# A GNN layer with a mixture of experts: groups of three blocks at a pitch of 50 slots instead of 48, begun at slot 94 instead of 112

## The chip, the cores and the metric

The kernel runs on one core of one Trainium2 chip. Its time is device microseconds of one execution. The median of three runs of the kernel before is 1458.81 us, from 1458.52 to 1459.66. The profile is of one further execution.

## The reference

`x` holds 6250 nodes of 256 features; `src` and `dst` hold 100000 edges, sorted by `dst`. A graph layer with attention comes first, then a layer with eight experts, of which each node uses two.

```python
h = jnp.einsum('ni,hid->nhd', layernorm(x), W)         # 4 heads of 64
e = einsum(h[src], a_src) + einsum(h[dst], a_dst); e = where(e > 0, e, 0.2 * e)
alpha = exp(minimum(e - segment_max(e, dst)[dst], 20.0))
out_h = segment_sum(alpha / (segment_sum(alpha)[dst] + 1e-08) * h[src], dst)
x = x + out_h.reshape(N, 256) @ W_out
t = layernorm(x); probs = softmax(t @ router_w.T); rw, re = top_k(probs, 2)
out = t                                                # combine: rw / rw.sum() at re
for e in range(8):
    out = out + combine[:, e:e+1] * (gelu(t @ w1[e] + b1[e]) @ w2[e] + b2[e])
x = x + out
```

## The kernel before

The nodes are 50 blocks of 125. A first part, which the change doesn't touch, computes `h` for all blocks, writes it to a table in memory and works out which edges go into which tile.

The second part is one long list of slots, and each engine has its own copy of it. A slot is one tile of 128 edges; a batch `it` is 16 slots, numbered `k`; there are 52 batches, 832 tiles. Every engine runs its list strictly in order, and semaphores tie the lists together.

For the edges of a batch, POOL gathers 16 tiles of table rows (L753) into one of three ring buffers. DVE and PE then hand a chain back and forth at fixed places of the batch: PE's `d_of_edges` (L1110) at k = 0, DVE's `front` at 2, PE at 3, DVE's `inside`, PE at 5, DVE's `across`, PE at 7, DVE's `whole`, PE at 9, DVE's `argument`. ScalarE (ACT) turns the result into attention weights at k = 10 (`weigh`, with the table of Exp), and DVE multiplies them into the gathered rows at k = 11 to 14 (`message`, L861). DVE builds one-hot matrices (`onehot`, L796) at k = 4, 6, 8 and 15, and PE waits for these at its places 5, 7, 9 and at the next batch's opening. In each slot PE sums one tile into its block (L1153), and ACT copies a finished sum out (L1385) and zeroes the bank (L1387).

Beside the edges run the nodes' later steps, in groups of three blocks (17 groups, the last of two). A group has a list of 48 places `s`. `experts(g, s)` computes six places for each of eight experts: the hidden layer (`hidden`, L1180), ACT's `gelu` (L1411), the output (`output`, L1226) and DVE's `accumulate` (L990). `prepare(g + 1, s)` runs in the same places for the group that comes next: `divide` at 8, the projection and `residual` at 11 to 19, `variance` at 21, POOL's `deviations` (a power that writes `rstd`, L759), `norm` (which writes `xn`, L929) at 24, the split of the transposed input at 29 and 31, the router on PE at 35, `best_two` and `differences` at 36 and 37, ACT's `router` (L1431, Exp) at 42 and DVE's `combine` (L964 to L975), which ends in the routing weights `cmb`, at 47.

`place(it)` maps a batch to a group and to its first place. Three batches are one group, so place `s` always falls on `k = s % 16`. Groups from 12 on are prepared six places later (`behind`), since their last edges come later than the plain place for `divide`. The activation tables for Exp and Gelu exclude each other; `LATE` holds three Gelus back to the place behind `weigh`. `FIRST` names the places at which PE puts a group's products ahead of the slot's edges.

The order on POOL matters here: `deviations(g + 1)` stands in the same list as the gathers for the batch three ahead.

## Time and profile before

| | before |
|---|---|
| median of 3 runs | 1458.81 us |
| profiled execution | 1463.91 us, span 1461.7 us |
| mean granted TensorE clock | 0.955 of full speed |
| PE busy | 1310.2 us, 90% |
| DVE busy | 1102.0 us, 75% |
| ACT busy | 985.4 us, 67% |
| POOL busy | 835.7 us, 57% |
| chain that ended last | PE 47%, DVE 18%, ACT 11%, POOL 8%, issue 6% |

The busy shares are over the whole span. The span has a first part of some 93 us, a stretch in which edges run with little beside them, a long stretch with edges and experts, and an end with experts alone. A row of a timeline has the start in us from the span's start, the length in us, the engine, the line, the operation with its output and inputs, and how many instructions were merged; in brackets stand the idle time ahead of it and what ended that.

### The profile page before, as it was taken

The page shows a single profiled execution, that of the slowest core. Times are in us where ns is not written, and L with a number is a line of the kernel's source. Part 1 is how long each engine was busy: PE and PEld are TensorE (multiplying, and loading weights), DVE is VectorE, ACT ScalarE, POOL GpSimd, SP SyncE. Part 2 cuts the span into 40 slices and gives each one's busy share as a digit, 9 for nine tenths or more (in the row PEclk, how much of TensorE's full clock was granted, in tenths as well). Part 3 has the DMA queues.
Part 4 walks back from the last instruction along what each step waited for, and adds up shares of the span by engine and source line. Part 5 has one row for each costly group of instructions (what it writes and reads, how often), then busy time and mean ns, then how long its engine had stood idle before and what let it go on. Part 6 is the DMA issues. An engine that isn't in the chain of part 4 may idle for free.

```text
span 1461.7 us, 24809 instructions
## 1 busy us (share of the span) xinstructions
PE 1310.2 (90%) x7177; PEld 1098.1 (75%) x7177; DVE 1102.0 (75%) x3062; ACT 985.4 (67%) x2522; POOL 835.7 (57%) x886
## 2 busy tenths in 40 slices
PE   5943776599999999999999999999999999999998
PEld 3732444488888888888888888888887878787887
DVE  6735766688888888888888888888887878888543
ACT  3732665477777777677777776777776878787723
POOL 1337777766666656566666665666665656660000
PEclk9975778699999999999999999999999999999999
DMA  9555554443434343434343434343434343474000
GB/s 220 145 174 148 150 174 142 119 134 104 141 104 140 106 138 106 138 106 139 107 138 109 136 111 133 108 136 109 136 111 133 108 136 104 140 92 64 3 17 18
DMA packets 89789, 174.52 MB, mean 119 GB/s; under 512 B 22471, under 2 KB 56081, under 8 KB 89625
## 3 DMA queue, kind: packets, MB, share of 16 engines
q0 software_dynamic: 40448, 111.89, 30.1%
q1 hardware_dynamic: 48103, 60.78, 13.5%
q8 instruction: 60, 0.98, 0.3%
q10 hardware_dynamic: 1106, 0.27, 0.1%
q14 instruction: 72, 0.59, 0.1%
HBM read 159.26 MB, written 14.43 MB: 119 GB/s over the span
## 4 chain that ended last, share of the span: by engine, by line
PE 47%; DVE 18%; ACT 11%; POOL 8%; issue 6%; ACTq 3%; DMA 0%; DVEq 0%; POOLq 0%
PE ob L1226 14%; PE agg_ps L1153 13%; PE hb L1180 11%; POOL ring L753 8%; DVE ring L861 4%; ACT agg_ps L1387 3%; PE ob L1262 3%; ACT acc L1385 3%; DVE y L990 2%; ACTq L662 2%; DVE oh L796 2%; PE ob L1232 2%; ACT L1398 1%; ACT hT L1411 1%; ACT L1411 1%
## 5 line engine op out<-in xcount | busy, mean ns | idle before, releaser
L753 POOL DMA_INDIRECT ring<-table,srcE x832 | 803.7, 966 | 424.6 <-issue 214.4
L1153 PE MATMUL agg_ps<-ring,oh 128*128 128x260 f32 x1664 | 524.8, 414 | 17.5 <-ACT agg_ps L1387 16.4
L1385 ACT COPY acc<-agg_ps x831 | 307.2, 370 | 210.8 <-PE agg_ps L1153 134.0
L1226 PE MATMUL ob<-w_sb,hT 128*125 128x256 f32 x1600 | 409.4, 381 | 7.3 <-DVE y L990 7.0
L1153 PEld LDWEIGHTS agg_ps<-ring,oh 128*128 128x128 f32 x1664 | 299.3, 200 | 66.4 <-ACT agg_ps L1387 28.1
L1226 PEld LDWEIGHTS ob<-w_sb,hT 128*125 128x125 f32 x1600 | 295.7, 187 | 61.2 <-issue 17.4
L1387 ACT COPY agg_ps<-zc 128x260 f32 x832 | 314.6, 378 | 28.6 <-issue 2.3
L861 DVE TENSOR_TENSOR ring<-ring,kbank 128x1024 f32<-128x1024 f32 x208 | 244.4, 1212 | 41.4 <-ACT ring L1403 41.1
L1411 ACT ACTIVATE hT<-hb,b_sb 128x375 f32<-128x375 f32 (+1 forms) x272 | 153.9, 566 | 121.1 <-PE hb L1180 120.2
L990 DVE SCALAR_TENSOR_TENSOR y<-ob,cmb,y 125x256 f32<-125x256 f32 x400 | 188.2, 473 | 56.2 <-PE ob L1226 49.5
L1180 PE MATMUL hb<-xTh,w1l 128*128 128x376 f32 (+1 forms) x544 | 186.3, 424 | 0.0
L796 DVE TENSOR_TENSOR oh<-kbank,relE 128x512 f32<-128x512 f32 x208 | 140.6, 676 | 0.8
L1180 PE MATMUL hb<-xTl,w1h 128*128 128x376 f32 (+1 forms) x544 | 136.6, 332 | 0.0
L1180 PE MATMUL hb<-xTh,w1h 128*128 128x376 f32 (+1 forms) x544 | 135.8, 331 | 0.0
L1180 PEld LDWEIGHTS hb<-xTh,w1l 128*128 128x128 f32 x544 | 102.2, 191 | 15.2
L1180 PEld LDWEIGHTS hb<-xTh,w1h 128*128 128x128 f32 x544 | 97.6, 189 | 0.0
L1180 PEld LDWEIGHTS hb<-xTl,w1h 128*128 128x128 f32 x544 | 97.3, 189 | 0.0
L759 POOL TENSOR_TENSOR rstd<-mv,root_ 125x3 f32<-125x3 f32 (+1 forms) x17 | 14.8, 870 | 116.4 <-DVE mv L923 116.3
L1411 ACT ACT_TABLE_LOAD x50 | 64.2, 1283 | 0.9
L486 PE MATMUL bank<-wcat,xnT 128*125 128x264 f32 x200 | 57.3, 412 | 5.0 <-DVEq L325 2.9
L1398 ACT ACT_TABLE_LOAD x44 | 56.5, 1283 | 0.8
L1110 PE MATMUL kbank<-d,OT 128*128 x832 | 28.9, 169 | 28.6 <-DVE oh L796 16.8
(285 smaller groups left out, 1339.4 us busy)
## 6 DMA issues: line engine op xcount, KB each, us to landing
OT<-relb_d SPq DMA_DIRECT2D x52, 512.0 KB
ring<-table,srcE POOLq DMA_INDIRECT x832
y<-in_x_dram SPq DMA_DIRECT2D x50, 125.0 KB
out_dram<-y SPq DMA_DIRECT2D x50, 125.0 KB
table<-hrow SPq DMA_DIRECT2D x25, 227.5 KB
acc<-in_x_dram SPq DMA_DIRECT2D x2, 1568.0 KB
acc<-in_L_ffn_w_dram SPq DMA_DIRECT2D x1, 2048.0 KB, 10.3
w_sb<-in_L_ffn_w_dram SPq DMA_DIRECT2D x1, 2048.0 KB, 11.9
```

The source lines that it names most:

```text
L486: m = T.matmul(bank[2 + b % 3][0:Q, 0:WIDE], xnT[:, b % 2, k, :], wcat[:, k, :], start=k == 0, stop=k == KC - 1)
L753: pool.indirect_dma_start(out=rings[b % RING][:, k, :], out_offset=None, in_=table[:, :], in_offset=bass.IndirectOffsetOnAxis(ap=srcE[:, t ...
L796: v.tensor_tensor(oh[:, (4 * b + q) % OHQ], iota_ps.unsqueeze(1).to_broadcast([P, 4, P]), relE[:, t0:t0 + 4].unsqueeze(2).to_broadcast([P, ...
L861: v.tensor_tensor(m, m, al.to_broadcast([P, 4, H, DH]), ALU.mult).then_inc(S["msg"], 1)
L990: v.scalar_tensor_tensor(y[0:Q, u, i, :], o[0:Q, 0:D], cmb[0:Q, u, i, e:e + 1], y[0:Q, u, i, :], ALU.mult, ALU.add).then_inc(S["ya"], 1)
L1153: T.matmul(bank_of[k // 8][k % 8], oh[:, (4 * b + q) % OHQ, k % 4, :], rings[b % RING][:, k, :], start=False, stop=True, skip_group_check= ...
L1180: t = T.matmul(out_, a, b_, start=j == 0, stop=j == len(terms) - 1)
L1226: t = T.matmul(o[0:Q, 0:D], hT[:, e % 2, f, cols], w2_sb[:, e, f, :], start=f == 0, stop=f == KC - 1)
L1385: A.copy(row_of[h][k % 8], closed[h][k % 8]).then_inc(S["ev"], 1)
L1387: A.copy(coming[h][k % 8], zc[:, 0:1].to_broadcast([P, ROW])).then_inc(S["zr"], 1)
L1398: A.activation(warm2[:, :], zc[0:1, 0:1], ACT.Exp).then_inc(S["wm"], 1)
L1411: A.activation(hT[:, e % 2, f, 0:w], hbank[f][:, 0:w], ACT.Gelu, bias=b1_sb[:, e, f:f + 1]).then_inc(S["gl"], 1)
```

## The change

`START` and `PER` are now counted in slots: group `g` begins at slot 94 + 50 g, where it began at 112 + 48 g. `place` maps each slot, not each batch, to a group and a place `s` from 0 to 49; the last two places are empty (`experts` returns there at once). The six-place shift `behind` is gone. Since 50 is not a multiple of 16, a place falls on another `k` in each group. ACT's Gelus are laid out by a table that holds those at k = 9, 10 and 11 back until `weigh` is done, and its router goes to a place from 40 to 45 that falls on k = 10, if there is one, else to 42. There are now 59 batches in the list instead of 58.

```diff
 parts = lambda g: [range(0, 2)] + ([range(2, 3)] if size(g) == 3 else [])
-START = 7
-PER = 3 * BT
+START = 94
+PER = 50
...
         bytes_of = lambda g: 16 * (GB * (g // 2) + size(g))
-        LAST = START + 3 * GROUPS
-        behind = lambda g: 6 if g >= 12 else 0
-        def place(it):
-            return ((it - START) // 3, (it - START) % 3 * BT) if it >= START - 3 else (None, 0)
+        LAST = -(-(START + PER * GROUPS) // BT)
+        def place(it, k):
+            n = BT * it + k - START
+            return (n // PER, n % PER) if n >= -PER else (None, 0)
...
                         sp.dma_start(w2_sb[:, :, :, :], w2.rearrange("e (k p) n -> p e k n", p=P)).then_inc(ld_ffn, 16)
-                    p, s = place(it)
-                    if p is not None and s == 0:
-                        if p >= 1:
-                            store_y(p - 1)
-                        if p + 1 < GROUPS:
-                            load_x(p + 1)
-                store_y(GROUPS - 1)
+                    for k in range(BT):
+                        p, s = place(it, k)
+                        if p is not None and s == 0 and p <= GROUPS:
+                            if p >= 1:
+                                store_y(p - 1)
+                            if p + 1 < GROUPS:
+                                load_x(p + 1)
+                if place(LAST - 1, BT - 1)[0] < GROUPS:
+                    store_y(GROUPS - 1)
...
                     for q in range(QUADS):
-                        p, s0 = place(it)
-                        if p is not None and p + 1 < GROUPS and s0 == BT and q == (3 if behind(p + 1) else 1):
+                        p, s = place(it, 4 * q)
+                        if p is not None and p + 1 < GROUPS and 20 <= s < 24:
...
                         split_b2()
-                    p, s0 = place(it)
+                    p, s = place(it, k)
                     if p is not None and 0 <= p < GROUPS:
-                        if s0 + k == 1:
+                        if s == 1:
                             begin_y(p)
-                        experts(p, s0 + k)
-                        if s0 + k == 2:
+                        experts(p, s)
+                        if s == 2:
...
                     if p is not None and p + 1 < GROUPS:
-                        prepare(p + 1, s0 + k - behind(p + 1))
-                        if s0 + k == 3 * BT - 1:
+                        prepare(p + 1, s)
+                        if s == 47:
...
                         if q < GROUPS:
-                            now = e - behind(q) // 6
+                            now = e
...
                             hidden(p + 1, 0, s % 6 // 2)
-                        prepare(p + 1, s - behind(p + 1))
+                        prepare(p + 1, s)
...
                 for it in range(-1, LAST):
-                    p, s0 = place(it)
                     for k in range(BT):
-                        s = s0 + k
-                        if s in FIRST:
+                        p, s = place(it, k)
+                        front = k == 0 or s == 25
+                        if front:
...
                         edges(it, k)
-                        if s not in FIRST:
+                        if not front:
...
-                GELUS = [s for s in range(3 * BT) if s % 6 in (0, 2)]
-                LATE = {26: 2, 42: 2, 44: 1}
+                GELUS = [s for s in range(6 * NE) if s % 6 in (0, 2)]
+                gelus = {}
+                for g_ in range(-1, GROUPS):
+                    after = {}
+                    for at in GELUS:
+                        n = START + PER * g_ + at
+                        held = {9: 3, 10: 2, 11: 1}.get(n % BT, 0) if n // BT + 1 < NBAT else 0
+                        slot = n + held
+                        if after and slot <= after["last"]:
+                            slot = after["last"] + 1
+                        after["last"] = slot
+                        gelus[slot] = (g_, at // 6 + 1, at % 6 // 2)
+                def router_slot(q):
+                    n = START + PER * (q - 1)
+                    best = [s for s in range(40, 46) if (n + s) % BT == 10 and (n + s) // BT + 1 < NBAT]
+                    return best[0] if best else 42
...
                             continue
-                        s = s0 + k
                         if p + 1 < GROUPS:
-                            prepare(p + 1, s - behind(p + 1))
-                            if s == 3 * BT - 1 if behind(p + 1) else s == 42:
+                            prepare(p + 1, s)
+                            if s == router_slot(p + 1):
...
                             weights(p)
-                        for at in GELUS:
-                            if at + LATE.get(at, 0) == s:
-                                e, f = at // 6 + 1, at % 6 // 2
-                                if e < NE and 0 <= p < GROUPS:
-                                    gelu(p, e, f)
-                                elif e == NE and p + 1 < GROUPS:
-                                    gelu(p + 1, 0, f)
+                        if it * BT + k in gelus:
+                            g_, e, f = gelus[it * BT + k]
+                            if e < NE and 0 <= g_:
+                                gelu(g_, e, f)
+                            elif e == NE and g_ + 1 < GROUPS:
+                                gelu(g_ + 1, 0, f)
```

POOL's list, around the first powers of the second part (`ring<-table` are gathers, `rstd<-mv` the powers of group 0, 1, ...):

```order
 L191 UNCONDITIONAL_BRANCH
 L744 UNCONDITIONAL_BRANCH
-L753 DMA ring<-table,srcE 128x260 x132
+L753 DMA ring<-table,srcE 128x260 x112
+L759 TENSOR_TENSOR rstd<-mv,root_ 125x3
+L753 DMA ring<-table,srcE 128x260 x52
 L759 TENSOR_TENSOR rstd<-mv,root_ 125x3
 L753 DMA ring<-table,srcE 128x260 x48
```

The power of group 0 moved ahead by 20 gathers; the distances are then 52 and 48 in turn instead of 48.

DVE's list before, at the end of a batch, where group 1's `combine` begins (`ring<-ring` are messages, `oh` the one-hot for which PE opens the next batch, `agg_ps` the rescaling):

```order
L861 TENSOR_TENSOR ring<-ring,kbank 128x16x64 x2
L990 SCALAR_TENSOR_TENSOR y<-ob,cmb,y 125x256
L796 TENSOR_TENSOR oh<-kbank,relE 128x512
L854 TENSOR_TENSOR agg_ps<-agg_ps,sc 128x260
L990 SCALAR_TENSOR_TENSOR y<-ob,cmb,y 125x256
L964 TENSOR_REDUCE sm<-ex 125x3
L965 RECIPROCAL rsm<-sm 125x3
```

And now, the same `combine` of group 1:

```order
L861 TENSOR_TENSOR ring<-ring,kbank 128x16x64
L964 TENSOR_REDUCE sm<-ex 125x3
L965 RECIPROCAL rsm<-sm 125x3
L966 TENSOR_TENSOR pr<-ex,rsm 125x6
L967 TENSOR_REDUCE psm<-pr 125x3
L968 TENSOR_SCALAR psm<-psm 125x3
L969 RECIPROCAL rps<-psm 125x3
L970 TENSOR_TENSOR wt<-pr,rps 125x6
L972 TENSOR_TENSOR cmb<-cmb,wt 125x24
L973 TENSOR_TENSOR cmb<-cmb,wt 125x24
L975 TENSOR_TENSOR cmb<-cmb 125x72
L796 TENSOR_TENSOR oh<-kbank,relE 128x512
```

Its ten instructions moved from behind the one-hot and the rescaling to a place between the last message and the one-hot. In other groups they stand elsewhere.

## Rows read from the trace of the kernel before

**Rows 1.** The page, span in 40 equal slices: busy tenths of an engine.

```profile
PE   5943776599999999999999999999999999999998
```

**Rows 2.** Stretches: length, busy us (instructions) of PE, PEld, DVE, ACT, POOL, clock, DMA.

```profile
130.80:270.30 139.50, 90.46 (x365) 58.60 (x362) 90.28 (x222) 77.56 (x222) 106.37 (x111) 0.73 0.52 148
...
292.60:1386.50 1093.90, 1061.52 (x5991) 909.64 (x5988) 890.18 (x2458) 819.39 (x2055) 666.15 (x691) 1.00 0.43 116
```

**Rows 3.** Timeline of POOL around the power of group 0.

```profile
259.00 0.95 POOL L753 DMA_INDIRECT ring<-table,srcE  x1 [0.30 <-issue]
260.25 0.95 POOL L753 DMA_INDIRECT ring<-table,srcE  x1 [0.30 <-issue]
261.22 0.89 POOL L759 TENSOR_TENSOR rstd<-mv,root_ 125x3 f32<-125x3 f32 x1
```

**Rows 4.** Timeline of DVE, from that power's input to its reader.

```profile
245.75 0.17 DVE L923 SCALAR_TENSOR_TENSOR mv<-stat,mv 125x3 f32<-125x3 f32 x1
...
262.15 1.26 DVE L929 TENSOR_SCALAR xn<-y,mv,rstd 125x256 f32<-125x256 f32 x3 [13.27 <-POOL rstd L759]
```

**Rows 5.** PE's waits, 583.7 to 656.9: us in total, times, longest.

```profile
PE agg_ps L1153 <- ACT agg_ps L1387: 1.0, 1, 1.0
PE ob L1226 <- DVE y L990: 0.6, 1, 0.6
PE kbank L1127 <- DVE oh L796: 0.4, 1, 0.4
```

**Rows 6.** Timeline of PE, openings of batches 7, 19, 22, 43 and 46.

```profile
292.14 0.56 PE L1110 MATMUL kbank<-d,OT 128*128 x16
...
583.31 0.56 PE L1110 MATMUL kbank<-d,OT 128*128 x16
...
656.45 0.56 PE L1110 MATMUL kbank<-d,OT 128*128 x16
...
1168.37 0.56 PE L1110 MATMUL kbank<-d,OT 128*128 x16 [0.81 <-DVE oh L796]
...
1242.53 0.56 PE L1110 MATMUL kbank<-d,OT 128*128 x16 [0.79 <-DVE oh L796]
```

**Rows 7.** Timeline of PE, two tiles at the opening of batch 21.

```profile
633.72 0.56 PE L1110 MATMUL kbank<-d,OT 128*128 x16
634.14 1.12 PE L1153 MATMUL agg_ps<-ring,oh 128*128 128x260 f32 x4
635.10 1.03 PE L1226 MATMUL ob<-w_sb,hT 128*125 128x256 f32 x4
```

**Rows 8.** Waits from 1386 us to the end.

```profile
PE ob L1291 <- DVE cmb L975: 1.8, 2, 1.2
```

**Rows 9.** Timeline of DVE in batch 21: best two, then the end and `combine`.

```profile
642.33 0.19 DVE L942 TENSOR_REDUCE lg<-ob 125x24 f32<-125x48 f32 x1
...
643.43 0.69 DVE L796 TENSOR_TENSOR oh<-kbank,relE 128x512 f32<-128x512 f32 x1
...
655.38 0.68 DVE L796 TENSOR_TENSOR oh<-kbank,relE 128x512 f32<-128x512 f32 x1
...
656.87 0.17 DVE L964 TENSOR_REDUCE sm<-ex 125x3 f32<-125x24 f32 x1
...
658.85 0.23 DVE L975 TENSOR_TENSOR cmb<-cmb 125x72 f32<-125x72 f32 x1
```

**Rows 10.** Timeline of PE, the same batch.

```profile
644.18 0.41 PE L1127 MATMUL kbank<-CCP,picks 128*128 128x32 f32 x2 [0.44 <-DVE oh L796]
```

**Rows 11.** Timeline of ACT, a table load and what follows it.

```profile
1430.26 1.28 ACT L1411 ACT_TABLE_LOAD   x1
1431.56 0.47 ACT L1411 ACTIVATE hT<-hb,b_sb 128x250 f32<-128x250 f32 x1
```

**Rows 12.** Stretches, one group.

```profile
583.70:656.90 73.20, 70.88 (x410) 60.88 (x406) 60.17 (x168) 54.34 (x137) 47.23 (x49) 1.00 0.43 122
```

**Rows 13.** PE's waits, 1168.8 to 1242.9, a group prepared six places later.

```profile
PE agg_ps L1153 <- ACT agg_ps L1387: 1.6, 3, 0.9
```

More of the change, by code:

```diff
@@ L1001, in experts @@
                         e, j = s // 6, s % 6
+                        if e == NE:
+                            return
                         if j == 1:
@@ L1236, in after_output @@
                         if 0 <= g < GROUPS:
-                            pe.wait_ge(S["ya"], YC(g, e + behind(g + 1) // 6, 1))
+                            pe.wait_ge(S["ya"], YC(g, e, 1))
                     def prepare(g, s):
@@ L1307, in experts @@
                         three = size(g) == 3
+                        if e == NE:
+                            return
                         if j in (0, 2) and e < NE - 1:
@@ L1321, in experts @@
                             bias(g, 0)
-                    FIRST = (0, 16, 25, 32)
                     def products(p, s):
@@ L1443, in _ @@
                     for it in range(-1, LAST):
-                        p, s0 = place(it)
                         for k in range(BT):
+                            p, s = place(it, k)
                             if it * BT + k == W1AT:
```

## The prediction

> **What bounds the kernel now.** I read the page's slices first. PE stands at 9 tenths from the ninth slice to the last but one, and at 3 to 7 tenths in the six before [rows 1]. So there are two regimes. The table of stretches gives their size: from 130.8 to 270.3 us PE is busy 90.46 of 139.5 us at a granted clock of 0.73 of full speed, while POOL is busy 106.37; from 292.6 to 1386.5 us, the 15 groups that run beside edges, PE is busy 1061.52 of 1093.9 us [rows 2]. The front goes at the pace of POOL's gathers, the middle at that of PE.
>
> The timelines then say what the front waits for. POOL issues its gathers one after the other, 1.25 us apart (259.00, 260.25), and puts `rstd` of group 0 behind its 132nd gather, at 261.22 [rows 3]. VectorE (DVE) had written the input of that `rstd` at 245.75, and stood still for 13.27 us before `xn` at 262.15 [rows 4]. The power is late because it is queued, not because its input is.
>
> In the middle the waits of one group (583.7 to 656.9) are small: PE waits 1.0 us for ScalarE's zeroing, 0.6 and 0.4 us for DVE [rows 5]. From one batch start to that three batches later, 583.31 to 656.45, a group takes 73.14 us; a group from the twelfth on, whose preparation comes six slots later, takes 74.16 (1168.37 to 1242.53) [rows 6].
>
> **The front, step by step.** A slot is one tile of 128 edges, a batch 16 slots, and PE's row for `kbank<-d,OT` opens a batch. With the new table `rstd` of group 0 stands behind 112 gathers instead of 132: 20 x 1.25 = 25.0 us less, so at 236.2, and `xn` at 262.15 - 25.0 = 237.1. Its input is asked for 20 slots earlier too, which at POOL's pace is again about 25 us, to some 221; the stall of 13 us stays as long and comes earlier. From `xn` (slot 88) to the first group's experts (slot 112, 292.14 [rows 6]) it was 24 slots and 30.0 us. Now it is 26 slots (68 to 94); two more at POOL's 1.25 us make 32.5. The experts begin at 237.1 + 32.5 = 269.6 instead of 292.1: 22.5 us earlier.
>
> That isn't all gain. The 18 slots between 94 and 112 ran alone and now run beside experts, on PE's time. Two tiles take PE from 634.14 to 635.10, 0.48 each; the 16 small products that open a batch take 0.42 (633.72 to 634.14), 0.03 a slot, and the four short steps of the edge chain about 0.05 [rows 7]. 18 x 0.56 = 10.1 us. Net: 12.4 us less. That twelve slots of group 14 now fall behind the last edge changes nothing here: it is the same PE work in a place where PE is just as dense.
>
> **What goes.** The six-slot shift of groups 12 on goes: 74.16 - 73.14 = 1.0 us, for three groups beside edges 3.1. Behind the last edge PE waits twice, 1.8 us in all, for the routing weights `cmb` [rows 8]; the shift and its late router cause that, and two empty slots now lie between. Together 4.9 us. Group 0's division reads tiles up to 49 at slot 52, and later groups have more room, so I cost the wait for edges at nothing; two empty slots are its cover. SP's loads and stores move by up to a batch within their own queue and stay ahead of their readers: nothing, by 3 us at most.
>
> Without new waits the span is 1461.7 - 12.4 - 4.9 = 1444.4.
>
> **What comes.** 50 is not a multiple of 16. Each group's work now meets the edge chain at another place, eight places in turn, and DVE and PE hand over to each other five times a batch. How little room there is, the trace shows. Choosing the two best experts takes DVE 1.1 us (642.33 to 643.43) ahead of a one-hot that PE wants, and PE waits 0.44 us at 644.18 [rows 9, 10]. The next batch's opening follows its one-hot (655.38 + 0.68 = 656.06) by 0.39 us at 656.45.
>
> Take `combine`, ten small steps from 656.87 to 659.08, 2.21 us [rows 9]. Before, it comes behind the one-hot and the rescaling, where PE doesn't ask. Of the 14 beside dense work it now falls four times between the messages and that one-hot (slots 9, 11, 13 and 13 of a batch), six times ahead of another hand-over (slots 3, 5, 7), and four times where it does no harm. Among the messages the price is at least 2.21 - 0.39 = 1.8 us, and up to 4.7, since three slots without products (47 to 49) bring PE there some 2.9 us sooner. I take 2.5, near the row: 4 x 2.5 = 10. At the other places it lies between 0 (DVE has idle time ahead of it) and 2.21 - 1.1 + 0.44 = 1.6: I take 1.0, six times, 6. The normalisation, division and residual are moved in the same way: between 0 and 1.5 us a group. The groups with the six-slot shift are the nearest row, and their preparation, moved against both, costs little beyond its late router: I take 3 us in all.
>
> ScalarE gets 14 more table loads (115 in the new order against 101), since most routers no longer fall beside the edges' exponentials. One takes 1.30 us from its start to the next operation (1430.26 to 1431.56) [rows 11], 18 us in all on an engine that is busy 54.34 of 73.2 us [rows 12]. That is mostly hidden. In the group whose router needs its own pair PE waits 1.6 us for ScalarE [rows 13], in the other 1.0 [rows 5]: 0.6 a pair, with some five pairs more beside edges 3 us. With that cover gone it would be 18.
>
> On that load the Trainium skill (ScalarE: Activation LUTs, What ACT_TABLE_LOAD costs) counts a drain of about 1.38 us besides the load's 1.28. By it the 14 loads would be 37 us on ScalarE and the term 6 instead of 3, an estimate. The rows show the next operation right behind the load, with no drain.
>
> Sum of what comes: 10 + 6 + 3 + 3 = 22 us, with ends at 5 and 45. The span becomes 1444.4 + 22 = 1466.4, that is 4.7 us or 0.3% more. The profiled execution itself took 1463.9 us, its span 1461.7; the median of the runs shown is 1458.81. So I predict 1458.8 + 4.7 = 1463.5 us.
>
> **Rivals.**
> 1. The new places are absorbed; this ends on the other side. For it: DVE is busy only 60.17 of 73.2 us in a group [rows 12], and the shifted groups lose only 1.0 us. Against it: the 0.39 and 0.44 us above. If what comes is 5 us, the time is 1458.8 - 17.3 + 5 = 1446.5. It decides below 17.3 us of new waits, 1.2 us a group.
> 2. The hand-overs cost a group 3 us, as when every displaced step, not `combine` alone, stands ahead of a one-hot. For it: five hand-overs a batch. Against: a shifted group shows one such wait, 0.81 us [rows 6]. 14 x 3 = 42: 1458.8 - 17.3 + 42 = 1483.5.
> 3. The front doesn't start earlier by 22.5 us but by half: what follows `xn` is bound by DVE's chain, or the next gathers aren't there. For it: the clock of 0.73 there [rows 2]. Against: POOL runs on during the stall and had batches in hand after it. 11 us are lost: 1474.7 with the forecast's waits.
>
> **How the numbers follow.** Forecast 0.45, with its own range from 1454 to 1473; rival 1 0.31, rival 2 0.15, rival 3 0.09. About 0.2%, 2.9 us, is what a measurement of this kernel can tell from no change: faster means below 1455.9, slower above 1461.7. Of the forecast's 0.45 I put 0.04 below, 0.13 between and 0.28 above; of rival 1 0.29 below and 0.02 between; rival 2 is all above; rival 3 splits 0.03, 0.02, 0.04. Faster 0.36, the same 0.17, slower 0.47. The range from 1444 to 1482 leaves out the better half of rival 1's spread, the worse half of rival 2 and little else.
>
> **What would show it.** Right: `xn` of group 0 near 237 behind a wait of 13 us or more for `rstd`; the first expert output near 271 instead of 293; groups of about 75.5 us (73.14 + 2 x 0.56 + 1.3 or so), uneven; PE's waits for `oh` at batch openings the longest new entry, longest where `combine` stands between messages and one-hot; 115 table loads. Wrong: groups at 74.3 us and no new entry among PE's waits (rival 1); even the groups without a displaced `combine` over 76 us (rival 2); a first output after 280 (rival 3).

## The result, and the profile after

The changed kernel takes 1516.89 us, the kernel before, beside it on the same chips, 1459.16 (eight runs each): a ratio of 1.0403, 95% interval 1.0385 to 1.0420. The forecast was 1463.5 us. The side was right, slower, and the size was not: the time lies above the whole range that was given. The profiled execution has a span of 1514.6 us against 1461.7, 52.9 more; by the medians it is 57.7, as the profiled execution of the kernel before lay 4.8 us above its median.

PE's slices after the change, busy tenths of the span, against [rows 1]:

```profile
PE   5925666999999998989899999899999889898998
```

The dense stretch begins one slice earlier, as forecast, but it isn't whole any more: 8s stand among the 9s to the end. In numbers, from the first group's first slot to the fifteenth group's; columns as in [rows 2]. Before:

```profile
292.60:1316.80 1024.20, 992.94 (x5632) 851.12 (x5629) 842.07 (x2323) 766.86 (x1924) 663.08 (x688) 1.00 0.44 121
```

After:

```profile
264.80:1373.40 1108.60, 1030.49 (x5732) 871.23 (x5733) 871.12 (x2387) 809.78 (x1999) 688.08 (x710) 0.99 0.43 116
```

PE's idle time in these fourteen groups rose from 31.3 to 78.1 us, its busy time by 37.6. A group's pitch below is always the time from the first product of the tile in its slot 0 to that of the next group. The difference of the spans falls into three parts:

| part | before, us | after, us | change | forecast |
|---|---|---|---|---|
| start to the first group's slot 0 | 292.6 | 264.8 | -27.8 | -22.5 |
| fourteen groups beside edges | 1024.2 (73.2 each) | 1108.6 (79.2 each) | +84.4 | about 75.5 each |
| last group and end | 144.9 | 141.2 | -3.7 | |

The loss is all in the groups: 3.7 us a group too little forecast, 52 us in all. That the front did 5.3 us better than was forecast is mostly chance: the first part, which the change doesn't touch, was 3.6 us shorter in this execution. The first gathers of POOL, before and after:

```profile
93.62 0.94 POOL L753 DMA_INDIRECT ring<-table,srcE  x1 [36.79 <-POOLq L191]
```

```profile
90.07 0.94 POOL L753 DMA_INDIRECT ring<-table,srcE  x1 [33.72 <-POOLq L191]
```

From there to the first group it took 199.0 us before and takes 174.7 now, 24.3 less. The lengths of the groups don't hang on it. By the place of a batch on which a group begins, counted from the 1st to the 16th, its pitch in the changed kernel is:

| place | 15th | 1st | 3rd | 5th | 7th | 9th | 11th | 13th |
|---|---|---|---|---|---|---|---|---|
| us | 82.8, 82.0 | 74.8, 74.6 | 77.7, 77.7 | 80.7, 81.0 | 79.3, 78.8 | 80.5, 78.5 | 80.5 | 79.7 |

The front first, by the rows that answer [rows 3] and [rows 4]. POOL, the power of the first group, and then VectorE (DVE), from the power's input to its reader:

```profile
232.32 0.90 POOL L759 TENSOR_TENSOR rstd<-mv,root_ 125x3 f32<-125x3 f32 x1
```

```profile
220.13 0.17 DVE L923 SCALAR_TENSOR_TENSOR mv<-stat,mv 125x3 f32<-125x3 f32 x1
...
233.26 1.26 DVE L929 TENSOR_SCALAR xn<-y,mv,rstd 125x256 f32<-125x256 f32 x3 [9.40 <-POOL rstd L759]
```

`xn` was forecast at 237.1 and comes at 233.26; the shorter first part accounts for nearly all of the difference. The stall goes along, but not whole: from the input's end to the reader it is 13.0 us (220.30 to 233.26) where it was 16.2 (245.92 to 262.15), and DVE has nothing to do for 9.40 of them, where it was 13.27. Now PE's waits in the groups: line, what for, us in total, times, longest. Before (292.6 to 1316.8 us):

```profile
PE agg_ps L1153 <- ACT agg_ps L1387: 12.3, 19, 1.2
PE ob L1226 <- DVE y L990: 7.0, 14, 0.6
PE kbank L1127 <- DVE oh L796: 4.8, 11, 0.4
...
PE kbank L1110 <- DVE oh L796: 2.4, 3, 0.8
```

After (264 to 1374 us):

```profile
PE agg_ps L1155 <- ACT agg_ps L1389: 19.4, 29, 1.9
PE kbank L1133 <- DVE oh L796: 13.4, 17, 1.5
PE kbank L1129 <- DVE oh L796: 11.7, 15, 1.8
PE kbank L1112 <- DVE oh L796: 7.8, 10, 1.5
PE ob L1234 <- DVE y L990: 7.1, 6, 1.5
PE ob L1228 <- DVE y L990: 5.5, 14, 0.6
```

(L1127, L1110 and L1153 of before are L1129, L1112 and L1155 of after.) The forecast named the wait at batch openings, L1112, as the longest new entry. It is there, 7.8 us against 2.4, and its longest, 1.5 us at 347.2 and 982.4, are where `combine` stands at slot 13 of a batch, as forecast; but it is one of five. The largest new ones are steps of the edge chain, L1133 and L1129; PE also waits longer for ScalarE's zeroing, and newly for the experts' sums `y` ahead of the preparation's transposes (L1234).

### The profile page after: what moved, and what is told of

The parts are those of the page before. It is cut to its first block, busy times and chain, and to the rows that moved or that the text cites. A ratio compares the mean times of both kernels' runs of the same rounds, so it can differ in the third digit from the quotient of the medians.

```text
span 1514.6 us, 24824 instructions
## 1 busy us (share of the span) xinstructions
PE 1324.8 (87%) x7177; PEld 1102.4 (73%) x7177; DVE 1108.7 (73%) x3062; ACT 1007.5 (67%) x2537; POOL 840.2 (55%) x886
## 4 chain that ended last, share of the span: by engine, by line
PE 43%; DVE 18%; ACT 16%; issue 8%; POOL 7%; ACTq 1%; DVEq 0%; POOLq 0%
PE ob L1228 13%; PE agg_ps L1155 11%; PE hb L1182 10%; POOL ring L753 7%; DVE ring L861 6%; ACT agg_ps L1389 4%; ACT acc L1387 3%; ACT L1415 3%; DVE y L990 3%; PE ob L1264 2%; DVE oh L796 2%; ACT hT L1428 2%; ACT L1428 1%; PE ob L1234 1%; PE kbank L1112 1%
## 5 line engine op out<-in xcount | busy, mean ns | idle before, releaser
L1155 PE MATMUL agg_ps<-ring,oh 128*128 128x260 f32 x1664 | 530.0, 416 | 26.7 <-ACT agg_ps L1389 25.3
L1387 ACT COPY acc<-agg_ps x831 | 307.0, 369 | 206.2 <-PE agg_ps L1155 119.8
L1228 PE MATMUL ob<-w_sb,hT 128*125 128x256 f32 x1600 | 414.1, 384 | 7.7 <-DVE y L990 5.7
L1155 PEld LDWEIGHTS agg_ps<-ring,oh 128*128 128x128 f32 x1664 | 298.1, 201 | 82.3 <-ACT agg_ps L1389 40.0
L1389 ACT COPY agg_ps<-zc 128x260 f32 x832 | 314.6, 378 | 28.6 <-issue 2.3
L990 DVE SCALAR_TENSOR_TENSOR y<-ob,cmb,y 125x256 f32<-125x256 f32 x400 | 189.3, 475 | 84.4 <-PE ob L1228 77.2
L1428 ACT ACTIVATE hT<-hb,b_sb 128x375 f32<-128x375 f32 (+1 forms) x272 | 153.7, 565 | 132.0 <-PE hb L1182 130.9
L1182 PEld LDWEIGHTS hb<-xTh,w1l 128*128 128x128 f32 x544 | 102.4, 192 | 15.7
L1112 PE MATMUL kbank<-d,OT 128*128 x832 | 29.1, 169 | 32.6 <-DVE oh L796 20.6
```

The source lines that it names most:

```text
L990: v.scalar_tensor_tensor(y[0:Q, u, i, :], o[0:Q, 0:D], cmb[0:Q, u, i, e:e + 1], y[0:Q, u, i, :], ALU.mult, ALU.add).then_inc(S["ya"], 1)
L1155: T.matmul(bank_of[k // 8][k % 8], oh[:, (4 * b + q) % OHQ, k % 4, :], rings[b % RING][:, k, :], start=False, stop=True, skip_group_check= ...
L1182: t = T.matmul(out_, a, b_, start=j == 0, stop=j == len(terms) - 1)
L1228: t = T.matmul(o[0:Q, 0:D], hT[:, e % 2, f, cols], w2_sb[:, e, f, :], start=f == 0, stop=f == KC - 1)
L1387: A.copy(row_of[h][k % 8], closed[h][k % 8]).then_inc(S["ev"], 1)
L1389: A.copy(coming[h][k % 8], zc[:, 0:1].to_broadcast([P, ROW])).then_inc(S["zr"], 1)
```

## The experiments

Kernels that ran once are read by their traces; the kernel before took 1460.7 to 1462.4 us beside them.

### The shift without empty places

Four kernels are the changed code with 48 slots a group and another start: slot 128, the first place of a batch; 120, the ninth; 122, the eleventh; and 122 with the preparation six slots later, so that it stands on the batch's old places.

```diff
-    START = 94
-    PER = 50
+    START = 128      # 120, 122
+    PER = 48
```

For the last one also:

```diff
-                            prepare(p + 1, s)
+                            prepare(p + 1, s - 6)
```

with POOL's power and PE's waits for it moved alike, and the router's exponential put at slot 47.

> The changed program with groups begun at slot 128 and a pitch of 48: every place falls on the same slot of a batch as before the change, and no six-place shift is needed. If the loss comes from the places' meeting with the edge chain, a group takes 72.9 us from its first slot to the next group's, as before. If it comes from something else that the changed program does (its layout of Gelus, its router's place, its order of PE's products), a group takes 75 us or more. The whole is some 20 us over the kernel before either way, since 16 more slots run alone in front.

> The same with groups begun at slot 120: no empty places, a constant offset of 8 slots to the batch. By the theory of the places a group takes about 77 to 79 us (the changed kernel's groups at this offset took 80.5 with two empty places, which are worth 1.1 to 2). By the rival that the two empty places cost the time (ScalarE and VectorE bound there), a group takes 73 to 74.

> Offset 10, no empty places. By the places 77 to 79 us a group (80.5 in the changed kernel), by the empty places 73 to 74.

> Offset 10, and the preparation of the next group six places later, so that its steps (division, residual, normalisation, best two) fall on the slots of a batch on which they fell before the change; the experts' steps stay 10 off, combine at slot 9 of a batch. If the preparation's meeting with the edge chain is what costs, a group takes 73 to 75 us; if the experts' own steps and combine cost it, as much as without this shift, 77 to 79.

Measured: 1466.95 us aligned, 4.9 more than the kernel before beside it, with a pitch of 72.9 (72.84 on average); 1510.14 us from slot 120, a pitch of 76.0; 1529.5 from 122, 76.9; 1507.72 with the preparation on its old places, 75.9. The first of these tests the forecast's sum where no place is moved. Its groups begin 18.4 us later (311.0 against 292.6), 16 slots less run beside experts (16 x 0.56 = 9.0), and the late preparation and the tail's wait go (4.9): +4.5 by the sum, +4.9 measured. So those terms hold, to what one run can tell. And a shift alone costs 3 to 4 us a group, of which the preparation's places are 1.0 in the kernel from 122.

What it looks like is to be seen at a group's beginning in the kernel from slot 120. The timeline of ScalarE (ACT): L1387 copies a finished sum out, L1389 zeroes the bank, L1415 loads the table for the edges' exponentials, and L1419 is the first of these.

```profile
685.48 1.28 ACT L1415 ACT_TABLE_LOAD   x1
686.77 0.20 ACT L1415 ACTIVATE warm<-zc 1x1 f32<-1x1 f32 x1
686.93 0.46 ACT L1457 COPY oT<-ob 24x375 f32<-24x375 f32 x1
687.30 0.56 ACT L1458 ACTIVATE xTl<-ob,sign 24x375 fp32r<-24x375 f32 x1
687.76 0.35 ACT L1387 COPY acc<-agg_ps  x1
...
688.46 0.22 ACT L1419 ACTIVATE kbank<-arg 128x64 f32<-128x64 f32 x1
...
689.24 0.38 ACT L1389 COPY agg_ps<-zc 128x260 f32 x1
```

And PE:

```profile
690.02 0.70 PE L1155 MATMUL agg_ps<-ring,oh 128*128 128x260 f32 x2 [1.65 <-ACT agg_ps L1389]
```

The two copies of the routing weights (L1457, L1458, 0.83 us) stand in slot 1. In the aligned kernel that is a batch's second place, where nobody is in a hurry. Here it is the tenth, between the table load for the edges' exponentials and those exponentials; the evacuations and zeroings of two tiles come behind all of it, and PE waits 1.65 us. The prediction had looked at no step of ScalarE but the loads.

### What an empty place costs

The aligned kernel with 64 slots a group: 16 of them, a whole batch, have no work of the experts.

```diff
-    PER = 48
+    PER = 64
-                        if e == NE:
+                        if e >= NE:
```

> The groups begin at slot 128, on a batch's first place, and go with 64 slots, so 16 places of each group have no work of the experts. The whole time says little (the edges end in the middle of the tenth group); what counts is the pitch of the groups that lie beside edges, against the 72.9 us of aligned_128. By the prediction's sum an empty place costs 0.56 us: 72.9 + 16 x 0.56 = 81.9 us. Rival: with no matmuls of the experts to run in between, PE reaches each step of the edge chain before VectorE has made it, and an empty place costs what a batch alone costs, 18.08 / 16 = 1.13 us (batch 2 of the kernel before): 91.0 us, with PE's waits for the edge chain (one-hots, argument, running maxima) in the empty batch.

The whole time is 1604.04 us. From the second group's slot 0 at 401.3 to the tenth's at 1147.5 a group takes 93.3 us: (93.3 - 72.9) / 16 = 1.27 us for an empty place, more than either theory had. A part of it is TensorE's clock: over these eight groups the granted clock is 0.96 of full speed, as it falls to 0.50 (1.2 GHz) for a few us in six of the eight empty batches and, three times, some 10 us behind one. In the two groups where it stays at 1.00 (from 495.3 and from 775.5) a group takes 92.2 us, 1.21 a place. One empty batch against one with experts, in the first of these two groups; columns as in [rows 2]:

```profile
568.00:587.20 19.20, 12.05 (x63) 7.47 (x64) 15.24 (x43) 13.80 (x40) 14.22 (x16) 1.00 0.47 133
522.10:545.60 23.50, 22.84 (x134) 19.91 (x133) 19.36 (x54) 17.96 (x46) 16.51 (x18) 1.00 0.42 116
```

PE's timeline in the empty batch, the four steps of the edge chain:

```profile
572.12 0.30 PE L1120 MATMUL kbank<-ident,eC 128*64 128x128 f32 x1 [1.50 <-DVE eC L805]
...
574.05 0.41 PE L1123 MATMUL kbank<-XmP,picks 128*128 128x32 f32 x2 [0.76 <-DVE oh L796]
...
576.61 0.41 PE L1129 MATMUL kbank<-CCP,picks 128*128 128x32 f32 x2 [1.20 <-DVE oh L796]
...
579.58 0.33 PE L1133 MATMUL kbank<-ident,FRP 128*128 128x128 f32 x1 [1.37 <-DVE oh L796]
```

The batch with half of PE's work takes 19.2 us instead of 23.5. PE comes to each step of the chain before DVE has made it, and the steps follow one another 1.9 to 3.0 us apart. In the batch with experts they are 2.8 to 4.0 us apart (from 525.13), and PE waits for none of them. Beside experts an edge slot costs what PE works in it; without them it costs the chain's own pace.

### Two steps taken out

Of the changed kernel, once nine of combine's ten steps, and once the router's exponential (replaced by a copy).

```diff
-                        link(v.tensor_reduce(sm[0:Q, 0:n], ex[0:Q, 0:n, 0:NE], AX, ALU.add))
...
-                              v.tensor_tensor(o2, o2, wt[0:Q, 0:n, 1:2].to_broadcast([Q, n, NE]), ALU.mult))
```

```diff
-                        A.activation(ex[0:Q, 0:n, :], dif[0:Q, 0:n, :], ACT.Exp).then_inc(S["exr"], 1)
+                        A.activation(ex[0:Q, 0:n, :], dif[0:Q, 0:n, :], ACT.Copy).then_inc(S["exr"], 1)
```

> The changed kernel with nine of the ten small VectorE steps of combine left out (the weights of the two best experts are not worked out; only the last sum stands). By the prediction's step combine is the main price of the displaced work, 16 us of the 22 that it let come: about 1499 us. By the theory that every displaced hand-over costs (preparation, gelu, running maxima, empty places) combine is one of many, and a group loses only its own wait behind it, 0.3 to 0.6 us: 1506 to 1512 us.

> The changed kernel with the router's exponential replaced by a copy, so that its 15 exponentials and the table loads that they force fall out (95 to 101 loads instead of 115; the weights come out other). By the prediction's step the 14 added loads cost 3 us: about 1512 us. Rival: ScalarE's loads are what its zeroing of the next tile waits for, 1.3 us for each of the 14 to 20: 1490 to 1497 us, with PE's wait for the zeroing back from 25.3 to 16.4 us.

Without combine's steps: 1508.73 us, and the fourteen groups 8.5 us shorter, half of the 16 that the prediction had put there. Among the messages it was 4.7 us (10 forecast), ahead of other hand-overs 2.1 (6 forecast, and two of these six groups got 1.9 us longer), and 1.8 where it should have done no harm. The same edit was not tried in the aligned kernel, so these are upper bounds of what the places cost. Without the router's exponential: 1507.9 us, the groups 11.9 us shorter; that lies between the two expectations and fits neither. The groups of ScalarE's table loads, count, busy us and mean ns; first of the changed kernel, then without that exponential:

```profile
L1428 ACT ACT_TABLE_LOAD x57 | 73.1, 1283 | 1.0
L1415 ACT ACT_TABLE_LOAD x46 | 59.0, 1283 | 0.8
L1448 ACT ACT_TABLE_LOAD x10 | 12.8, 1283 | 0.2
```

```profile
L1428 ACT ACT_TABLE_LOAD x47 | 60.3, 1283 | 1.1 <-PE hb L1182 0.3
L1415 ACT ACT_TABLE_LOAD x46 | 59.0, 1283 | 0.8
```

A router that isn't beside the edges' exponentials costs a pair: its own load (L1448) and one more for the gelu behind it (L1428). Ten pairs are 20 loads; the time goes down by 0.6 us for each, not the 0.2 that the prediction's 3 us for 14 came to. The Trainium skill (ScalarE: Activation LUTs, Table sets: the hidden batching unit) says to batch activations by table set, exponential and gelu being in different ones. The runs agree with it: off the batch's places the order of sets breaks, and 115 loads stand where the aligned kernel has 93. The same page (What ACT_TABLE_LOAD costs) counts a drain besides the load; again none is seen, the next operation stands at 686.77 behind a load of 1.28 us from 685.48.

### All displaced steps of an engine made thin

Here the instructions stay, in the same places, but from the third group on they work on a few columns, or are left out where nothing hangs on them. On ScalarE these are the copies `oT` and `xTh`, the routing weights' two, and the router's exponential as a copy; on DVE division, residual, normalisation, `xTl`, choice and weights of the experts, the bias and the beginning of `y`. The experts' gelus, their sums and the edge chain stay whole. For instance:

```diff
-                        w = size(g) * Q
+                        w = size(g) * Q if g < 2 else 8
                         A.copy(cF[:, 0:w], ob1[0:3 * NE, 0:w]).then_inc(S["cc"], 1)
```

> The changed kernel; from the third group on ScalarE's steps of preparation and routing (the copies oT and xTh, the two of weights) work on a few columns only, and the router's exponential is a copy: the same instructions in the same places, nearly nothing in them, so part of the computation is left out. Beside the empty places (28 x 1.27 = 36 us) the shift costs about 53 us over 14 groups (6.3 us a group less 2.5). Theory 1, ScalarE's displaced steps stand between an edge step and a zeroing, which the prediction never counted: 25 us or more go beyond what the same edit saves in the aligned kernel, so under 1488 us. Theory 2, the prediction's (VectorE's displaced steps): hardly more than the 9 us of the exponential, 1504 to 1509 us. Theory 3, the experts' own gelus and sums are what meets the edge chain: as theory 2.

> The changed kernel; from the third group on VectorE's steps of preparation, routing and bias are left out or work on a few columns (only the experts' sums into y and the edge chain stay whole), so part of the computation is left out. Theory 1: VectorE's displaced steps are the smaller part: 8 to 20 us go beyond what the same edit saves aligned. Theory 2: 30 us or more go beyond that, under 1480 us. Theory 3: under 10 us beyond the aligned saving.

> The control: the same thinning of ScalarE's steps in the aligned kernel (slot 128, 48 slots a group, 1467 us). There they stand where nobody waits, by every theory: 1455 to 1467 us, a pitch of 72 to 72.9 us.

> The control: the same thinning of VectorE's steps in the aligned kernel. By every theory PE is the bound there and 1.8 us of waits a group are all there is to save, less than half of it VectorE's: 1450 to 1465 us, a pitch of 71.9 to 72.9 us.

| thinned | changed kernel, us | its 14 groups shorter by | aligned, us | its 14 groups shorter by | price of the places |
|---|---|---|---|---|---|
| ScalarE | 1503.94 | 15.0 | 1467.51 | -0.1 | 15.1 |
| VectorE | 1489.70 | 28.4 | 1454.36 | 11.6 | 16.8 |

The control is what makes this readable: VectorE's thinning saves 11.6 us even where nothing is displaced, so only 16.8 of its 28.4 are the price of the places. That is in the middle of theory 1's 8 to 20. ScalarE's 15.1 is well under theory 1's 25, and its time lies at the edge of theory 2's 1504 to 1509. Most of it is the router's exponential, 11.9 by itself: the copies add about 3 us.

These prices hold a part that is TensorE's clock. In the fourteen groups of the kernel before and of the aligned one the granted clock is 1.00 throughout; in the changed kernel's it is 0.50 (1.2 GHz) for the first 5 us and in six later stretches, 20.5 us together. Four of the six (from 348.4, 659.0, 901.3 and 983.2) lie at a group's beginning, on or right behind the two empty places, and PE had waited just before. The first of the six and what lay ahead of it, then the same four output products at half and at full clock:

```profile
343.00:348.40 5.40, 2.93 (x28) 2.47 (x29) 4.78 (x17) 3.63 (x11) 4.18 (x5) 1.00 0.43 118
348.40:351.80 3.40, 3.40 (x12) 2.51 (x10) 1.64 (x4) 1.14 (x4) 1.71 (x2) 0.50 0.75 241
```

```profile
348.78 1.91 PE L1228 MATMUL ob<-w_sb,hT 128*125 128x256 f32 x4
...
353.46 1.03 PE L1228 MATMUL ob<-w_sb,hT 128*125 128x256 f32 x4
```

By half of these stretches' length, the clock cost the changed kernel's groups at most 12.8 us. With ScalarE thinned it is 4.3 at most, with VectorE 7.8 and without the router's exponential 7.8. So up to 8 us of ScalarE's 15.1, up to 5 of VectorE's 16.8 and up to 5 of the exponential's 11.9 are the clock; the 3 us of the copies may be clock altogether. Whether the thinned steps had brought it down or chance did, one run of each doesn't tell; that the two engines cost about the same is not shown.

> The changed kernel with both thinnings (ScalarE's and VectorE's steps of preparation and routing nearly empty from the third group on; that part of the computation is left out). Measured so far, over 14 groups: 6.35 x 14 = 89 us more than aligned groups take, of which 36 for the empty places (28 x 1.27), 17 for VectorE's displaced steps, 13 for ScalarE's, 23 not told. Theory 1, the two engines' prices add up and the 23 us are something else (PE's own products of the preparation, or empty places that cost more here than in a whole empty batch): a pitch near 76.2 us, about 1476 us. Theory 2, they cover for each other (PE waits for the later of the two, so thinning one alone saves little): the 23 us go too, 74.5 us a group, about 1453 us.

> The control, both thinnings in the aligned kernel: as with VectorE's alone, a pitch of 71.8 to 72.1 us and 1452 to 1456 us, by either theory.

> Both thinnings with 48 slots a group from slot 120, so no empty places; the groups begin on a batch's ninth place. 76.0 us a group unthinned against 72.9 aligned. Theory 1 with PE's own products as the rest: 1 us or more above aligned_thin_both, 73 us or more. Theory 1 with costlier empty places as the rest, and theory 2: within 0.4 us of aligned_thin_both, 72.0 to 72.5 us, since any even start only renumbers which expert meets which place of a batch.

Measured: 1469.55 us (76.05 us a group), 1449.57 (71.8) and 1450.43 (71.8 from the third group on). With both, the changed kernel's groups are 43.9 us shorter and the aligned ones 14.7; 29.2 are the price of the places, nearly the 31.9 of one by one. So the prices add up, as theory 1 says, though both totals lie some us under what it gave. From slot 120 nothing is left of the 3.1 us of the shift once both are thin. But 76.05 stays 4.3 us above the aligned groups, 60 us in all. Part of it is to be seen behind the sixth group, which begins on the ninth place, where slots 47 to 49 hold no product of the experts. PE there, and then DVE (in these kernels PE's lines stand two further on: L1157 is L1155, L1135 is L1133):

```profile
718.55 1.12 PE L1157 MATMUL agg_ps<-ring,oh 128*128 128x260 f32 x4
721.44 0.33 PE L1135 MATMUL kbank<-ident,FRP 128*128 128x128 f32 x1 [1.76 <-DVE oh L796]
```

```profile
718.73 0.18 DVE L831 TENSOR_TENSOR XmP<-kbank,kmask 64x32 f32<-64x32 f32 x1 [0.51 <-PE kbank L1132]
...
720.32 0.47 DVE L991 SCALAR_TENSOR_TENSOR y<-ob,cmb,y 125x256 f32<-125x256 f32 x1
720.71 0.67 DVE L796 TENSOR_TENSOR oh<-kbank,relE 128x512 f32<-128x512 f32 x1
```

PE has done its two tiles by 719.7 and waits 1.76 us. DVE is busy throughout with the chain's `whole`, one sum of the experts and a one-hot, 718.73 to 721.38: 2.65 us, which experts' products cover elsewhere.

> Both thinnings, 48 slots a group from slot 126, so every group begins on a batch's fifteenth place and there are no empty places. The changed kernel with both thinnings had 79.7 and 76.6 us for its groups at that place. If it is the two empty places that cost this: 71.5 to 72.3 us a group here, as at the ninth place (71.76) and the first (71.6). If it is the place: 75 us or more.

> The same from slot 132, every group on a batch's fifth place, where the changed kernel with both thinnings had 76.7 and 77.8 us. Empty places: 71.5 to 72.3 us a group. The place itself: 75 us or more.

Here my argument fell that any even start only renumbers which expert meets which place. Without empty places a thinned group takes 73.9 us on the fifteenth place (1485.77 us in all) and 75.45 on the fifth (1501.19), against 71.8 on the first and the ninth. The fifth is dear by itself, the fifteenth lies between the two expectations. PE's waits in one group on the fifth place (688.2 to 763.9 us):

```profile
PE agg_ps L1157 <- ACT agg_ps L1391: 1.9, 3, 0.8
PE ob L1230 <- DVE y L1000: 0.7, 1, 0.7
PE kbank L1131 <- DVE oh L796: 0.6, 1, 0.6
PE ob L1236 <- DVE y L991: 0.4, 1, 0.4
PE ob L1230 <- DVE y L991: 0.3, 1, 0.3
```

The zeroing is the longest, 1.9 of 3.9 us; in one group of the aligned kernel, thinned alike, PE waits 1.0 us in all. PE's own products of the preparation stayed whole in these kernels, and so did the gelus; which of the two meets the edges badly on that place, the runs don't separate.

Subtracting these four places from the changed kernel's thinned groups leaves the two empty places: 0.8 us on the first place (72.6 - 71.8), 3.9 on the ninth (75.65 - 71.8), 2.7 on the fifteenth (76.6 - 73.9, without the first group, whose neighbour is unthinned), 1.8 on the fifth (77.25 - 75.45). The mean is 2.3 us for two, 1.15 each, beside the 1.21 to 1.27 of the whole empty batch. Both groups on the ninth place begin at half clock (0.50 from 646.2 and from 1253.8), which is at most 1.7 us of each one's 3.9.

### The stall of the front by itself

In the kernel before, POOL's power of the first group is put 12 gathers further forward, and nothing else is changed; then the second group's as well, by 4.

```diff
-                            if p is not None and p + 1 < GROUPS and s0 == BT and q == (3 if behind(p + 1) else 1):
+                            if (it, q) == (4, 2) if p == -1 else p is not None and p + 1 < GROUPS and s0 == BT and q == (0 if p == 0 else 3 if behind(p + 1) else 1):
```

(the first of the two kernels without the part on `p == 0`).

> The kernel before, with one step of POOL moved: the power of the first group's variance stands behind 120 gathers instead of 132, so ahead of the 12 that VectorE's 13.27 us wait at 262.15 us was for. By the theory that this wait sets the front: the group's preparation ends 12 to 13 us earlier in the same slots, and with it the end, 1446 to 1448 us. Rival: the wait only moves to the next thing that is late (the table rows of the four batches ahead, whose gathers now come after the power, or PE's transposes in the same slots): under 3 us, 1456 to 1459 us.

> before_early_power with the second group's power moved too, 4 gathers forward (behind 176 instead of 180). In before_early_power the experts begin 14.2 us earlier, but the first group then takes 78.7 us instead of 72.3, and VectorE waits there 4.8 us for that power, whose input was written 7.4 us ahead of it. If the same queueing gives back those 4.8 us: a first group of 74 us and 1448 to 1450 us. Rival: the first group is long because POOL's gathers are late for the edges, and the wait only moves: 1452 to 1455 us.

The first: 1453.2 us, a ratio of 0.9940 (0.9922 to 0.9958). POOL's power, which now waits for its input instead of being waited for, and its reader on DVE:

```profile
245.85 0.88 POOL L759 TENSOR_TENSOR rstd<-mv,root_ 125x3 f32<-125x3 f32 x1 [0.61 <-DVE mv L923]
```

```profile
248.49 1.14 DVE L929 TENSOR_SCALAR xn<-y,mv,rstd 125x256 f32<-125x256 f32 x3
...
323.29 1.06 DVE L929 TENSOR_SCALAR xn<-y,mv,rstd 125x256 f32<-125x256 f32 x3 [4.79 <-POOL rstd L759]
```

The 13.27 us of [rows 4] are gone and the experts begin 14.2 us earlier (278.4), 13.0 counted from the first gather. But only half of that reaches the end, between the two expectations, as the first group then takes 78.7 us instead of 72.3. The reason is the same queue one group later: at 323.29 the second group's `xn` has waited 4.79 us.

With that power four gathers earlier too, the first group takes 72.6 us, and the kernel 1449.29 us, as the first theory said: a ratio of 0.9929 (0.9909 to 0.9948). This is the fastest of all kernels that leave nothing out, 67.6 us under the changed kernel and 10.9 under the kernel before beside it. It gets these without moving any other step from its place.

## Why the prediction was wrong

**Front: held, but for the stall.** The power stood behind 112 gathers and came 25.3 us earlier, counted from the first gather, where 25.0 were forecast; to the first group it was 24.3, where 22.5 were. The stall was to stay as long; it shrank by 3.3 us, as its input came 22.1 us earlier and not 25. That changed nothing, since the power alone set `xn`. From `xn` to the first group it took 31.5 us, where 32.5 were worked out. Rival 3 (half the gain) is out.

**What goes: held** as far as it was tried: the aligned kernel gives +4.9 us where the terms for front, slots beside experts and the two waits give +4.5.

**The eighteen slots at 0.56 us: failed.** The step took PE's own time of an edge slot from a place where PE is dense, and charged it for slots which the new table makes empty. The slots of the front do go beside experts, but each group gets two places that have none. There the price is 1.15 to 1.27 us. It comes to 32 to 36 us for 28 such places instead of 15.7 (28 x 0.56), 16 to 20 us too little; this is an estimate, from four of the eight places and from whole empty batches, and some of it is the clock that falls there. The prediction had the cause in hand: it says that three slots without products bring PE to the next hand-over some 2.9 us sooner. It used that only as a bound on combine's price, and not for the chain itself, which is late for PE there even with nothing displaced.

**What comes, VectorE's displaced steps: right as a sum by luck, wrong in its parts.** 19 us were forecast (10 and 6 for combine, 3 for the others), and 16.8 were measured. Combine's own part was 8.5 at most instead of 16, and the other steps make up the rest, 8 or more instead of 3.

**What comes, ScalarE: failed.** Costed at 3 us for table loads, which were "mostly hidden", it costs 15.1, of which up to 8 are the clock. The count of loads was right, 115. Their cover was not: the pairs of the router alone are 11.9 us, 7 at least without the clock. The copies of weights and transposes, which the prediction left out, add 3 at most; they stand between exponentials and zeroings on some places, as in the rows from slot 120.

**What comes, the rest of the places: not in the sum at all.** With both engines' steps thin, a group still costs 0, 0, 2.1 and 3.7 us on the four places tried (first, ninth, fifteenth, fifth). If the other four are like them, that is 1.4 us a group, 20 us.

**TensorE's clock: not in the sum either.** The prediction's terms are all at full clock. The changed kernel's groups lost up to 12.8 us at 0.50; these are no further line, but a part of the first three below.

| over fourteen groups, against aligned ones, us | forecast | measured |
|---|---|---|
| empty places | 15.7 | 32 to 36 |
| VectorE's displaced steps | 19 | 17 |
| ScalarE's displaced steps | 3 | 15 (both engines together 29) |
| rest of the places | 0 | about 20, from four of eight places |
| sum | 37.7 | 89.0 |

With 29 for both engines the measured lines add up to 81 to 85 of 89.0 us. Rival 2, the hand-overs at 3 us a group, came closest with 1483.5 us, and its sign showed by half: of the four groups without a displaced `combine`, the two on the third place take 77.7 us, but the two on the first 74.6 and 74.8, under its 76. Its reason, steps ahead of one-hots, was one of three, and it had left the empty places at 0.56 us as well. Which of the experts' and PE's steps make up the rest of the places stays open.

## What to carry to other kernels

When two streams are laced into one order, the place of one against the other is a part of the tuning: list every step of every engine that a new pitch moves, ScalarE's short copies too, and price each by what is queued behind it there. A slot that lost its filler didn't shrink here to the bound engine's own work; it fell back to the pace of the dependency chain, which is read from a stretch in which that chain runs alone. And where a stall is an instruction queued behind others that it doesn't need, move that one instruction first, and then look at the next of its kind.

## What was not expected of the hardware

The empty batch shown keeps PE busy for 12.05 of 19.2 us with 63 instructions, where 16 tiles at the 0.48 us of [rows 7] would be 7.7. Over the fourteen groups PE's busy time rose by 37.6 us, though the same work was done, in 28 more slots (15.7 us at 0.56). Up to 12.8 us of this are the stretches at half clock, in which the same products count twice as long. So the idle time that the profile lists understates what an empty place loses; how much of the other 9 us is short waits within rows of several matmuls was not tried.
